# Every second low half of the attention weights: GpSimd subtracts it in place of VectorE

## The edit

In the four heads the low half of every step with an odd number goes to GpSimd, with a semaphore of its own; the even steps, and all of the second layer, stay on VectorE. Whoever waits for a low half asks which engine made it. Two semaphores of the start are joined to make room for the new one.

```diff
+        def lo_by_pool(q):
+            return q < NT * NB * H and q % 2 == 1
+
+        def lo_made(q):
+
+            if lo_by_pool(q):
+                return s_p7, sum(lo_by_pool(u) for u in range(q + 1))
+            return s_p6, sum(not lo_by_pool(u) for u in range(q + 1))
...
+            def p_lo(h, b, i):
+                q = step(h, b, i)
+                lo, n = DB[b]
+                pool.wait_ge(s_p5, q + 1)
+                nc.gpsimd.tensor_tensor(P[:, i, 1, lo:lo + n], TMP[:, q % NTMP, 0:n], P[:, i, 0, lo:lo + n],
+                                        ALU.subtract).then_inc(s_p7, 1)
+
+            for h in range(H):
+                for u in range(NT * NB):
+                    if lo_by_pool(step(h, 0, 0) + u):
+                        p_lo(h, *divmod(u, NT))
...
                 if q >= NTMP:
-                    act.wait_ge(s_p6, q - NTMP + 1)
+                    act.wait_ge(*lo_made(q - NTMP))
...
-                    if 2 <= u:
+                    if 2 <= u and not lo_by_pool(step(h, 0, 0) + u - 2):
                         p_lo(h, *divmod(u - 2, NT))
...
                     if c < 0:
-                        pe.wait_ge(s_p6, step(h, b, i) + 1)
+                        pe.wait_ge(*lo_made(step(h, b, i)))
```

More of the change, by code:

```diff
@@ L310, in build @@
         s_ce = sem("chunk_kept")
-        s_cs = sem("edges_in_reach_steps")
+        s_cs = sem("edges_in_reach_then_self_loops")
         s_pf = sem("p_tile_free")
@@ L316, in build @@
         s_gk = sem("general_chunk_kept")
-        s_ctok = sem("self_loops_in_counts")
         s_mt = sem("mask_transposed")
@@ L340, in build @@
         s_p6 = sem("p_lo")
+        s_p7 = sem("p_lo_by_gpsimd")
         s_att = sem("attention_group_done")
@@ L679, in load_ht @@
                     sp.wait_ge(s_h1s[(NB * H - 4) % 2], 32 * ((NB * H - 4) // 2 + 1))
-                    sp.wait_ge(s_p6, NT * NB * H)
+                    sp.wait_ge(*lo_made(NT * NB * H - 2))
+                    sp.wait_ge(*lo_made(NT * NB * H - 1))
                 elif j == 1:
@@ L1304, in _ @@
             V.tensor_tensor(own, own, idh[0:T, 0:T].unsqueeze(1).to_broadcast([T, NT - 1, T]), ALU.add
-                            ).then_inc(s_ctok, 1)
+                            ).then_inc(s_cs, 1)
             own = flat[:, (NT - 1) * (N + T):NT * N]
-            V.tensor_tensor(own, own, idh[0:T, 0:T], ALU.add).then_inc(s_ctok, 1)
+            V.tensor_tensor(own, own, idh[0:T, 0:T], ALU.add).then_inc(s_cs, 1)
             xt_lo(0)
@@ L1763, in counts @@
                             if c == 0:
-                                pe.wait_ge(s_ctok, 2)
+                                pe.wait_ge(s_cs, 5)
                             if c >= 3:
@@ L1952, in _ @@
                         if j == TB[b_].start:
-                            pe.wait_ge(s_p6, step(H, b_, i) + 1)
+                            pe.wait_ge(*lo_made(step(H, b_, i)))
                     for q, (lo, n) in enumerate(((0, DH + 1), (DH + 1, DH))):
```

## The computation

```python
# N = 1250 nodes, 768 features, H = 4 heads of 512; then a second layer of one head, then an FFN of 8 experts
h = (x @ W).reshape(N, H, C)
al_s, al_d = einsum('nhc,hc->nh', h, a_src), einsum('nhc,hc->nh', h, a_dst)
e = leaky_relu(al_s[src] + al_d[dst], 0.2)
ex = exp(e - segment_max(e, dst)[dst])
out = segment_sum(h[src] * (ex / segment_sum(ex, dst)[dst]), dst)
```

## The kernel as it stood

| | |
|---|---|
| median of three runs | 1366.8 us (1366.4 to 1366.89) |
| the profiled execution | 1367.77 us, its span 1366.0 us |
| busy over the span | PE 1239.5 us, VectorE (DVE) 895.7, ScalarE (ACT) 610.3, GpSimd (POOL) 162.3 |
| busy of 200 to 300 us | PE 78.06 us, DVE 94.45, ACT 54.33, POOL 0 |
| busy of 400 to 500 us | PE 88.76 us, DVE 85.91, ACT 58.23, POOL 0 |
| busy of 600 to 700 us | PE 93.85 us, DVE 72.63, ACT 60.09, POOL 0 |
| L1395 in the whole kernel | 150 instructions, 87.9 us; 120 of them in the four heads, 30 in the second layer |

### One profiled run, no edit

The page is one execution under the profiler, slowest core; times in us unless marked ns, Lnnn a source line. Parts: engine busy times, 40 slices in busy tenths (PEclk is TensorE's granted clock), DMA queues, the critical chain, the costliest instruction groups (busy, mean ns, idle before and its releaser), DMA issues.

```text
span 1366.0 us, 18379 instructions
## 1 busy us (share of the span) xinstructions
PE 1239.5 (91%) x7111; PEld 811.3 (59%) x7111; DVE 895.7 (66%) x1766; ACT 610.3 (45%) x1108; POOL 162.3 (12%) x144
## 2 busy tenths in 40 slices
PE   4997776987997999799989999999998889999996
PEld 3664443444544554455578888888654756666664
DVE  7989889989878987898724662444677333333440
ACT  5668434657435743596610662011321234444441
POOL 1000000000000000000000000400011834344322
PEclk9999997998998999999999999999799999999999
DMA  8243260343134312400655212512300487667532
GB/s 201 104 130 122 81 201 22 94 131 117 57 90 133 118 58 74 125 24 2 226 164 163 69 53 53 175 35 80 105 1 10 128 253 178 176 169 181 163 63 31
DMA packets 69922, 148.87 MB, mean 109 GB/s; under 512 B 10597, under 2 KB 34661, under 8 KB 69210
## 3 DMA queue, kind: packets, MB, share of 16 engines
q1 hardware_dynamic: 63179, 130.44, 31.3%
q0 software_dynamic: 6656, 17.26, 6.4%
HBM read 115.09 MB, written 34.59 MB: 110 GB/s over the span
## 4 chain that ended last, share of the span: by engine, by line
PE 51%; DVE 27%; ACT 8%; issue 7%; DMA 4%; POOL 2%; SPq 0%; POOLq 0%; DVEq 0%; ACTq 0%
PE PS L1727 44%; DVE sb L1359 4%; DVE sb L1380 3%; DVE sb L1278 3%; DVE sb L1395 2%; DVE sb L1388 2%; PE PS L1864 2%; DVE sb L1440 2%; DVE sb L1429 2%; DVE sb L1331 2%; DVE sb L1249 1%; PE PS L1769 1%; DVE sb L1447 1%; ACT sb L991 1%; ACT sb L981 1%
## 5 line engine op out<-in xcount | busy, mean ns | idle before, releaser
L1727 PE MATMUL PS<-sb,sb 128*125 128x384 f16 (+8 forms) x4404 | 784.6, 338 | 42.3 <-DVE sb L1254 23.7
L1727 PEld LDWEIGHTS PS<-sb,sb 128*125 128x125 f16 (+3 forms) x4404 | 541.8, 129 | 269.9 <-issue 59.8
L1864 PE MATMUL PS<-sb,sb 125*128 125x375 f16 (+1 forms) x1440 | 267.2, 347 | 0.0
L1864 PEld LDWEIGHTS PS<-sb,sb 125*128 125x128 f16 x1440 | 141.9, 99 | 122.0 <-issue 13.7
L981 ACT ACTIVATE sb<-sb 125x375 f32<-125x375 f32 (+1 forms) x150 | 81.5, 544 | 133.9 <-DVE sb L1380 133.5
L1571 DVE SCALAR_TENSOR_TENSOR sb<-sb,sb 128x2304 f16<-128x2304 f32 x27 | 68.8, 2558 | 89.4 <-ACT sb L1102 89.4
L795 POOL TENSOR_TENSOR sb<-sb,sb 125x768 f32<-125x768 f32 x10 | 18.0, 1841 | 845.5 <-DMA sb<-in_x_dram 845.5
L1380 DVE SCALAR_TENSOR_TENSOR sb<-sb,sb,sb 125x375 f32<-125x375 f32 (+1 forms) x150 | 95.4, 637 | 8.7 <-ACT sb L975 8.7
L975 ACT ACTIVATE sb<-sb,sb 125x375 f32<-125x375 f32 (+1 forms) x150 | 93.7, 628 | 4.8 <-DMA sb<-aa_d 4.8
L1395 DVE TENSOR_TENSOR sb<-sb,sb 125x375 f16<-125x375 f32 (+1 forms) x150 | 87.9, 586 | 0.1
L1388 DVE SCALAR_TENSOR_TENSOR sb<-sb,sb 125x375 f32<-125x375 f32 (+1 forms) x150 | 87.7, 585 | 0.1
(11 more groups left out here) (190 smaller groups left out, 1091.3 us busy)
## 6 DMA issues: line engine op xcount, KB each, us to landing
sb<-in_L_ffn_w_dram SPq DMA_DIRECT2D x24, 1152.0 KB, 5.6
sb<-in_L_gnn_W_dram SPq DMA_DIRECT2D x32, 384.0 KB, 4.2
sb<-xt_d SPq DMA_DIRECT2D x30, 375.0 KB, 4.4
sb<-mask_d SPq DMA_DIRECT2D x20, 546.9 KB
sb<-h_d SPq DMA_DIRECT2D x10, 1000.0 KB, 5.5
h_d<-sb SPq DMA_DIRECT2D x16, 375.0 KB, 4.0
sb<-aa_d SPq DMA_DIRECT2D x5, 1093.8 KB
h_d<-sb SPq DMA_DIRECT2D x8, 500.0 KB, 4.5
```

Of the source, the lines that this page charges most:

```text
L1727: ins = M(out_, lhs(a), rhs(b), start=first and a + b == 0, stop=last and a == 1)
L1864: ins = M(PS[:, t, 0:n], hb[:, i, pa, 128 * c:128 * c + 128], P[:, i, pb, lo:lo + n], start=i == 0 and pa + pb == 0, stop=i == NT - 1 and ...
```

## Timing with the edit

Slower: a run takes 0.58% more time than it did.

The changed kernel takes 1374.59 us (median of five runs, 1371.62 to 1378.29) against 1366.8 us: a ratio of 1.0058, 95% interval 1.0042 to 1.0073. It is slower, by about 8 us.

The account below looks back on a forecast made before the run. TensorE was taken as the busy engine, standing still for VectorE. Of 35.2 us freed on VectorE 33 us went back, leaving nothing; half of 4.7 us in head 0's projection was counted: 1364 us, range 1352 to 1377.

Parts of the forecast that it names:

- That two engines would exclude each other: Four heads: a VectorE instruction reading two SBUF operands and a GpSimd subtraction exclude each other; 0.24 us became 0.94 us.
- How much VectorE would lose: Four heads: 60 moved low halves free 35.2 us on VectorE; six of ten meetings, 0.92 us each, give back 33 us.
- Setting lost VectorE time against freed VectorE time: Four heads: 33 us held up on VectorE set against 35.2 us freed, nothing left over.
- Head 0's projection as a place of gain, half of 4.7 us: Head 0's projection: seven GpSimd steps beside VectorE's idle time or PSUM reads gain about 0.67 us each, 4.7 us, half counted.
- TensorE as the busy engine of the whole stage: Four heads, about 195 to 700 us: TensorE is busy but waits for VectorE, 23.0 and 19.5 us for low halves.
- The strongest way to the other side: Four heads: nearly every moved step blocks VectorE 0.92 us, 20 us busier, half reaching TensorE: 1377 us; chance of slower 0.38.

## Review

### Why the prediction was right and wrong

The main cause of the slowdown is that GpSimd's subtraction, which reads SBUF, holds up VectorE's instructions of two SBUF operands on the path of head 0, while the subtractions taken off VectorE there had stood ahead of a wait and freed little. In head 0's projection the hold-up lengthened four periods by 0.94 us each, and with the change made in the other three heads alone nothing measurable was lost (ratio 1.0004, 0.9984 to 1.0024). A subtraction of constants on GpSimd at the same 60 moments, which nobody needs, with VectorE's work left whole, made the kernel 1.54% slower (1389.82 us); GpSimd counting columns twice in the same time, which only writes SBUF, changed nothing that can be measured (1369.03 us, ratio 1.0008, 0.9990 to 1.0026).

- **That two engines would exclude each other: right.** It was read from one pair of rows of before, an addition of 0.24 us that took 0.94 us beside a GpSimd subtraction. In the changed kernel the multiplication by the counts takes 1.61 us in place of 0.67 where GpSimd came first, and GpSimd's subtraction of 500 columns up to 2.09 us where VectorE did, against 1.13 us undisturbed. The Trainium skill states this in "SBUF — State Buffer", section "Who interferes with whom": a VectorE instruction with two SBUF inputs contends with a GpSimd instruction that reads SBUF, and not with one that only writes it. The trace agrees with both halves: 1.62 us beside the reading subtraction, 0.67 us beside the writing column count.
- **How much VectorE would lose: oversized.** The forecast freed 60 low halves of 0.586 us, 35.2 us, and gave 33 us of that back, six of ten moved steps meeting such an instruction for GpSimd's whole length. The 35.2 us are summed durations that overlap their neighbours: with the odd low halves left out altogether VectorE's busy time, overlaps counted once, fell by 27.8 us. In the changed kernel it fell by 9.3 us, from 895.7 to 886.4 us, so that some 18.5 us were held up and not 33; in summed durations six groups that the change did not touch grew by 21.2 us. GpSimd's undisturbed subtraction, estimated at 0.83 and 1.10 us for 375 and 500 columns, took 0.90 and 1.13 us; with its waits the mean was 1.24 us.
- **Setting lost VectorE time against freed VectorE time: the step that failed.** The sum treated the two as one currency, so that 33 against 35 us left nothing over. VectorE was in fact left 9.3 us less busy, and the kernel was slower all the same. With the odd low halves left out, 27.8 us of VectorE's busy time, the kernel gained only 0.93%, 12.7 us. With GpSimd's scratch subtractions added, 20.2 us of VectorE's busy time cost 1.54%, 21.0 us. In head 0 freed and lost time balance (VectorE busy for 886.4 us with all four heads changed, 886.8 us with heads 1 to 3), and yet head 0 makes the difference between a ratio of 1.0058 and one of 1.0004. In head 0's projection a low half, the last link of its step, filled time until ScalarE was done; what was held up, the multiplication by the counts, is what ScalarE's rounding waits for: 5.6 us over the four heads of the changed kernel, where no such wait is listed before. The difference of 21.0 and 12.7 us, 8.3 us, is near the 7.9 us that the change cost, but each of the two is uncertain by about 4.5 us.
- **Head 0's projection as a place of gain, half of 4.7 us: wrong in sign.** This was the term that put the forecast below the time of before. Seven GpSimd steps were to fall beside VectorE's idle time or its PSUM reads. Five moved steps lay there, and an odd step's rounding ends while VectorE's next leaky step runs, with the multiplication by the counts next: GpSimd began at 217.43 us, and the multiplication behind it was stretched. That happened at four of the five, and each of those periods grew by 0.94 us, three from 8.27 to 9.21 us. Where it did not, the period stayed at 8.27 us, for the moved subtraction had stood just ahead of a wait for ScalarE, 0.58 us long, which became 1.17 us. Between a step early in head 0's projection and the start of the next projection the changed kernel lost 5.0 of the 6.1 us that it had lost by the last head.
- **TensorE as the busy engine of the whole stage: not so in head 0.** From 200 to 300 us VectorE was busy for 94.45 us before the change and TensorE for 78.06, so that a delay of VectorE's there had little to hide behind; from 600 to 700 us it was 72.63 against 93.85 us.
- **The strongest way to the other side named the mechanism,** VectorE held up on TensorE's path, but not its size: its 1377 us rested on VectorE being 20 us busier, and VectorE was 9.3 us less busy. That the range of 1352 to 1377 us holds the 1374.59 us is therefore luck; the single forecast, 1364 us, lay on the wrong side of the 1366.8 us.

That GpSimd makes a low half later does not explain the loss: TensorE waited 4.7 us for it in all, its waits for the weights' low halves together fell from 19.5 to 12.6 us, and ScalarE, which refills the ring of five tiles, has no wait for GpSimd in the profile. And it was not the number of moved steps: with the even steps moved, whose GpSimd work in head 0's projection falls beside VectorE's wait and PSUM reads, the kernel took 1365.15 us, a ratio of 0.9973 (0.9958 to 0.9989). Why GpSimd got in ahead of the multiplication by the counts at four of the five steps and behind it at the other stays open.

### What to carry to other kernels

Before moving an elementwise step to an idle GpSimd, look at which VectorE instructions will run beside it: here those with two SBUF operands waited for it (the multiplication of 500 columns took 1.61 us in place of 0.67), those with one of their operands in PSUM did not (27.9 us for 48 against 28.1), and a GpSimd instruction that only wrote SBUF held up nothing. Price the freed and the held-up time each by who waits behind it: in head 0's projection the step that ended just ahead of a wait for ScalarE freed nothing, and the one that ScalarE waited for cost its whole delay, 0.94 us. Where every second of a row of equal steps is moved, which of the two is moved can decide the sign: odd steps gave 1.0058, even ones 0.9973.

### What the runs showed of the hardware that was not expected

- An instruction's recorded duration holds its wait for the other engine on either side, GpSimd's too: its subtraction of 500 columns took from 1.13 to 2.09 us, VectorE's multiplication of 500 columns from 0.67 to 1.61 us. Who came first differed between like periods of the same kernel, though GpSimd's recorded start lay 0.22 us behind that of VectorE's leaky step both times (209.16 against 208.94 us, 217.43 against 217.21 us).
- The held-up multiplication ended 0.54 us after GpSimd did (217.86 + 1.61 = 219.47 against 217.43 + 1.50 = 218.93 us), less than its 0.67 us alone.
- GpSimd's counting of 500 columns, twice in 1.17 us beside two-operand VectorE instructions, left VectorE's busy time at 895.0 us against 895.7.
